# The first layer as a stream of its eight tiles, through shared PSUM banks

**Profile.** One profiled execution on the slowest core, in us unless ns is written; L12 is line 12 of the kernel. 1 busy time (PEld: TensorE's weight loads), 2 busy tenths in 40 slices (PEclk: granted clock), 3 DMA queues, 4 the chain that ended last, 5 costly groups with the idle time before them and its releaser, 6 DMA issues. The chain is left out here.

```text
span 2905.6 us, 36417 instructions
## 1 busy us (share of the span) xinstructions
PE 2338.9 (80%) x12902; PEld 1872.4 (64%) x12902; DVE 2120.5 (73%) x3492; ACT 1570.5 (54%) x3402; POOL 564.8 (19%) x368
## 2 busy tenths in 40 slices
PE   4994827958239998299999899993489889898898
PEld 4773416744127776288888688882367668677686
DVE  4446184661738885799998899997896887977875
ACT  3553325632227775288988788894433343343432
POOL 1003030030320000200000000003533433434331
PEclk8565855758669999599999899996599999999999
DMA  8000000000056562300000000001100000000002
GB/s 293 1 1 0 1 0 1 1 0 1 2 209 234 184 221 82 146 1 1 1 1 1 12 1 1 2 1 58 33 15 19 19 19 19 19 15 22 19 12 116
DMA packets 33704, 129.59 MB, mean 45 GB/s; under 512 B 5258, under 2 KB 7331, under 8 KB 28852
## 3 DMA queue, kind: packets, MB, share of 16 engines
q1 hardware_dynamic: 28916, 110.48, 10.8%
q0 software_dynamic: 4608, 16.78, 1.5%
HBM read 161.33 MB, written 40.89 MB: 70 GB/s over the span
## 5 line engine op out<-in xcount | busy, mean ns | idle before, releaser
L1715 DVE CUSTOM_DVE_ANT_0 a_probs<-psum,mask 128x1024 f32<-128x1024 f32 x256 | 310.5, 1214 | 53.1 <-PE psum L1604 53.1
L1724 DVE TENSOR_TENSOR a_PT_lo<-psum,a_PT_hi 128x512 fp32r<-128x512 f32 x512 | 328.7, 683 | 13.9 <-ACT a_PT_hi L1521 13.8
L1521 ACT ACTIVATE a_PT_hi<-psum 128x512 fp32r<-128x512 f32 x512 | 276.7, 593 | 69.7 <-PE psum L1616 69.1
L1511 ACT ACTIVATE a_probs<-a_probs,a_smin 128x1024 f32<-128x1024 f32 x256 | 294.8, 1152 | 12.9 <-DVE a_smin L1715 12.9
L1616 PE MATMUL psum<-ident,a_probs 128*128 128x128 f32 x2048 | 275.2, 277 | 11.7 <-DVE a_PT_lo L1724 11.4
L1633 PE MATMUL psum<-a_PT_hi,a_V 128*64 128x256 f32 x1024 | 277.5, 299 | 1.4 <-DVE a_PT_lo L1724 1.4
L1616 PEld LDWEIGHTS psum<-ident,a_probs 128*128 128x128 f32 x2048 | 233.4, 141 | 58.8 <-issue 27.3
L1380 DVE TENSOR_TENSOR We_lo<-We_raw,We_hi 128x2048 fp32r<-128x2048 f32 x92 | 209.9, 2292 | 59.6 <-ACT We_hi L1216 59.6
L1879 POOL TENSOR_TENSOR f_v<-f_v,f_round 128x1024 f32<-128x1024 f32 x64 | 154.2, 2409 | 469.6 <-DVE f_v L2075 469.6
L1633 PE MATMUL psum<-a_PT_lo,a_V 128*32 128x256 f32 x1024 | 235.7, 279 | 0.0
L2028 PE MATMUL psum<-f_W1T_hi,f_DT_hi 128*128 128x512 f32 x448 | 188.3, 420 | 50.6 <-DVE f_W1T_lo L2042 50.6
(11 more groups left out here) (298 smaller groups left out, 5391.0 us busy)
## 6 DMA issues: line engine op xcount, KB each, us to landing
We_raw<-in_we SPq DMA_DIRECT2D x92, 1024.0 KB
f_raw<-in_w SPq DMA_DIRECT2D x56, 256.0 KB, 2.6
e_hs<-e_slots SPq DMA_DIRECT2D x23, 512.0 KB, 3.3
e_results<-e_y SPq DMA_DIRECT2D x23, 512.0 KB, 2.7
X<-in_x SPq DMA_DIRECT2D x2, 2048.0 KB
out_x<-X SPq DMA_DIRECT2D x1, 4096.0 KB, 11.7
f_x<-out_x SPq DMA_DIRECT2D x8, 512.0 KB, 8.6
out_x<-f_x SPq DMA_DIRECT2D x8, 512.0 KB, 2.7
```

Source lines behind the costliest of these rows:

```text
L1511: act.activation(Pb[:, w % NPB, :], Pb[:, w % NPB, :], ACT.Exp, scale=-1.0, bias=smin[:, n % 2, h:h + 1], accum_out=rsum[:, n % 2, h:h + 1 ...
L1521: act.activation(PTh[j][:, 4 * half:4 * half + 4, h % 2, :], bank[4 + half].rearrange("p (c q) -> p c q", q=P), ACT.Copy).then_inc(done, 1)
L1715: dve.tensor_tensor_reduce(Pb[:, w % NPB, :], sc, mask[:, n % TB], -1.0, 3e38, ALU.add, ALU.min, smin[:, n % 2, h:h + 1]).then_inc(s_m, 1)
L1724: dve.tensor_tensor(PTl[j][:, c, h % 2, :], bank[4 + half].rearrange("p (c q) -> p c q", q=P), PTh[j][:, c, h % 2, :].bitcast(F32), ALU.su ...
```

**Timings so far.**

- time, median of 3: 2887.65 us (2884.16 to 2888.43)
- profiled execution, its time: 2907.34 us
- profiled execution, its span: 2905.6 us
- TensorE busy: 2338.9 us (80%)
- VectorE busy: 2120.5 us (73%)
- ScalarE busy: 1570.5 us (54%)
- GpSimd busy: 564.8 us (19%)
- mean granted TensorE clock: 0.851

**Task.**

```python
# B=2, l=512, H=256, C=4, RH=16, HS=16, NH=16 heads of HD=16, M=1024
qkv_in = rat_read(hidden_states, attn_read_w, ..., 3)   # einsum over C, layernorm over H
attn_out = attention(qkv_in, qkv_w, position_ids)       # causal, rope, 16 heads
hidden_states = rat_write(hidden_states, attn_out, ...)
mlp_in = rat_read(hidden_states, mlp_read_w, ..., 2)
gate = jnp.einsum('bli,oi->blo', g_in, mlp_in_w[0])
up = jnp.einsum('bli,oi->blo', u_in, mlp_in_w[1])
hidden_states = rat_write(hidden_states, jax.nn.silu(gate) * up, ...)

def rat_write(res, y, wod_w, wab_w, wab_b, du_w, du_b):
    o_d = y @ wod_w.T
    A_B = y @ wab_w.T + wab_b
    delta = softplus(o_d[..., H:] @ du_w.T + du_b)
    A_bar = exp(delta * -softplus(A_logit))
    B_bar = (A_bar - 1.0) / (A_neg - SSM_EPS) * B_proj
    return (hs * A_full + out * B_full).reshape(b, l, H * C)
```

**Patch.** The loops over phases and sequences become one loop over slots. A slot is one unit of attention (tile, head), 128 in all, and 16 slots are a tile's attention. Every other step of a tile has an offset in slots relative to the start of its attention (`STAGES`, from -27 to 54), so that in one slot an engine does its part of an attention unit and then the steps of other tiles that fall in that slot: tile n is in attention while tile n+1 is being read, and tiles n-1 to n-3 are written, read again, gated and written again. The loop runs from slot -27 to slot 166. All products outside attention take turns on three PSUM banks (5, 6, 7), with counted semaphores; attention keeps banks 0 to 4, two for scores, two for turned probabilities and one shared by outputs (two heads at a time) and the outputs turned back. The buffers of most steps hold one tile instead of four, `hid`, `kT` and `V0s` are rings of five, and `X` is loaded tile by tile. The decays (`abar`, `thb`, `ubuf`) have one buffer instead of two. ScalarE's function tables are loaded by hand: Exp of the attention, Exp and Tanh of the decays and Silu of the gate come from three tables, chosen at their place in the slots.

```diff
-        hid = r0.take("hid", [P, TB, D], F32)
-        hT_at = r0.at
-        hT = r0.take("hT", [P, TB, KD, P], F32)
-        yn_at = r0.at
-        yn = r0.take("yn", [P, TB, 3 * H], F32)
...
+        hid = r0.take("hid", [P, HR, D], F32)
+        hT0 = r0.take("hT0", [P, KD, P], F32)
+        hT1 = r0.take("hT1", [P, KD, P], F32)
+        yn = [r0.take(f"yn{s}", [P, (3 - s) * H], F32) for s in range(2)]
+        t2 = yn[0][:, 0:2 * H]
+        yst = [r0.take(f"yst{s}", [P, 3 - s, 6], F32) for s in range(2)]
+        ymv = [r0.take(f"ymv{s}", [P, 3 - s, 2], F32) for s in range(2)]
...
+        qs = r0.take("qs", [P, NH0, 4, HD0], F32R)
+        ks = r0.take("ks", [P, NH0, 4, HD0], F32R)
+        qT = r0.take("qT", [P, 2, NH0 // 2, P], F32R)
+        kT = r0.take("kT", [P, NH0 // 2, KR * P], F32R)
+        V0s = r0.take("V0s", [P, KR, NH0, 2, HD0], F32R)
...
+        STAGES = [("stats", 0, -27, 1), ("rstd", 0, -26, 1), ("norm", 0, -25, 1), ("hT", 0, -24, 2), ("y", 0, -22, 2),
+                  ("yst", 0, -21, 1), ("yrs", 0, -20, 1), ("yn", 0, -19, 1), ("ynT", 0, -18, 2), ("qkv", 0, -12, 2),
+                  ("hi", 0, -10, 1), ("lo", 0, -9, 1), ("lo2", 0, -8, 1), ("qT", 0, -6, 2), ("kT", 0, -5, 2),
+                  ("yT", 0, 24, 1), ("od", 0, 25, 1), ("dl", 0, 26, 1), ("z", 0, 27, 1), ("e1", 0, 28, 1), ("soft", 0, 29, 1),
+                  ("u", 0, 30, 1), ("decay", 0, 30, 1), ("A", 0, 31, 1), ("state", 0, 32, 1),
+                  ("hT", 1, 33, 2), ("y", 1, 35, 1), ("yst", 1, 36, 1), ("yrs", 1, 37, 1), ("yn", 1, 38, 1), ("ynT", 1, 39, 1),
+                  ("gu0", 1, 40, 2), ("gu1", 1, 42, 2), ("y2T", 1, 44, 2),
+                  ("od", 1, 45, 1), ("dl", 1, 46, 1), ("z", 1, 47, 1), ("e1", 1, 48, 1), ("soft", 1, 49, 1),
+                  ("u", 1, 50, 1), ("decay", 1, 50, 1), ("A", 1, 51, 1), ("state", 1, 52, 1), ("newx", 1, 53, 1),
+                  ("xst", 1, 54, 1)]
+        U = NT * NH0
+        START = min(off for _, _, off, _ in STAGES)
+        END = max(NH0 * (NT - 1) + max(off for _, _, off, _ in STAGES) + 1, U + 9)
+        def plan(slot):
+            for n in range(NT):
+                for name, s, off, nparts in STAGES:
+                    if NH0 * n + off == slot:
+                        for part in range(nparts):
+                            yield name, s, n, part
...
+        READERS = {"hT": 1, "y": 1, "ynT": 1, "qkv": 1, "qT": 1, "kT": 1, "yT": 1, "od": 2, "dl": 1, "z": 1, "gu0": 1, "gu1": 1,
+                   "y2T": 1}
+        SHARED = (5, 6, 7)
+        uses, written, read_, turns = {}, {b: 0 for b in SHARED}, {b: 0 for b in SHARED}, 0
+        for slot in range(START, END):
+            for name, s, n, part in plan(slot):
+                if name not in READERS:
+                    continue
+                bk = SHARED[turns % len(SHARED)]
+                turns += 1
+                written[bk] += 1
+                before = read_[bk]
+                read_[bk] += 2 if (name, part) == ("qkv", 1) else READERS[name]
+                uses[name, s, n, part] = bk, written[bk], before, read_[bk]
...
+        def writes(pe, name, s, n, part):
+            bk, _, before, _ = uses[name, s, n, part]
+            pe.wait_ge(s_read[bk], before)
+            return bank[bk], s_full[bk]
+        def reads(eng, name, s, n, part):
+            bk, count, _, _ = uses[name, s, n, part]
+            eng.wait_ge(s_full[bk], count)
+            return bank[bk], s_read[bk]
...
+            for n in range(2, NT):
+                sp.dma_start(X[:, n, :], xin[:, n, :]).then_inc(s_x[n], 16)
...
+            table = None
+            def need(name):
+                nonlocal table
+                if table != name:
+                    act.preload_act_table_set(name)
+                    table = name
+            need("exp_and_others")
...
+            def outputs(g):
+                act.wait_ge(s_pv, 2 * g + 2)
+                if g >= 2:
+                    act.wait_ge(s_ob, g - 1)
+                act.activation(OT0[g % 2][:].rearrange("p h q -> p (h q)"), bank[4][0:2 * HD0, 0:2 * P], ACT.Copy
+                               ).then_inc(s_ot, 1)
...
+            def decays(s, n, part):
+                need("exp_and_others")
+                act.wait_ge(s_m1, order[s, n] + 1)
+                act.activation(thb[:], abar[:], ACT.Tanh, scale=0.5)
+                act.activation(abar[:], abar[:], ACT.Exp, scale=-1.0).then_inc(s_A, 1)
...
+            def silu(half):
+                def does_(s, n, part):
+                    if part:
+                        return
+                    need("silu_and_others")
+                    src, done = reads(act, ("gu0", "gu1")[half], 1, n, 0)
+                    if half == 0 and n:
+                        act.wait_ge(s_hn, order[1, n - 1] + 1)
+                    act.activation(y2[:, 512 * half:512 * half + 512], src[:], ACT.Silu).then_inc(done, 1)
+                return does_
...
+            for slot in range(START, END):
+                u = slot - 5
+                if 0 <= u < U and u % 2 == 1:
+                    outputs(u // 2)
+                if 0 <= slot - 3 < U:
+                    high(slot - 3)
+                if 0 <= slot - 1 < U:
+                    probs(slot - 1)
+                if slot == -18:
+                    angles()
+                for name, s, n, part in plan(slot):
+                    if name in does:
+                        does[name](s, n, part)
...
+            def hT(s, n, part):
+                if s == 0:
+                    pe.wait_ge(s_h, n + 1)
+                else:
+                    pe.wait_ge(s_hn, order[0, n] + 1)
+                    pe.wait_ge(sm[0]["h3"], n + 1)
+                dst, done = writes(pe, "hT", s, n, part)
+                for c in range(4):
+                    kc = 4 * part + c
+                    ins = pe.transpose(dst[:, c * P:c * P + P], hid[:, n % HR, kc * P:kc * P + P], ident[:])
+                ins.then_inc(done, 1)
...
+            def scores(u):
+                n, h = divmod(u, NH0)
+                nk = (n % TB + 1) * P
+                rows = slice(64 * (h % 2), 64 * (h % 2) + 64)
+                if h == 0:
+                    for part in range(2):
+                        copied(pe, "qT", 0, n, part)
+                        copied(pe, "kT", 0, n, part)
+                if u >= 2:
+                    pe.wait_ge(s_sm, u - 1)
...
+            def pv(u):
+                n, h = divmod(u, NH0)
+                t = n % TB
+                if h == 0:
+                    copied(pe, "qkv", 0, n, 1)
+                pe.wait_ge(s_pts, u + 1)
+                if h == 1 and n:
+                    pe.wait_ge(s_ya, n)
+                if u % 2 == 0 and u:
+                    pe.wait_ge(s_ot, u // 2)
...
+            for slot in range(START, END):
+                if 0 <= slot < U:
+                    scores(slot)
+                if 0 <= slot - 3 < U:
+                    turn_probs(slot - 3)
+                u = slot - 6
+                if 0 <= u < U and u % 2 == 1:
+                    turn_back(u // 2)
+                if 0 <= slot - 4 < U:
+                    pv(slot - 4)
+                for name, s, n, part in plan(slot):
+                    if name in does:
+                        does[name](s, n, part)
...
+            def state(s, n, part):
+                i = order[s, n] + 1
+                dve.wait_ge(s_A, i)
+                dve.wait_ge(s_u, i)
+                dve.scalar_tensor_tensor(out=ubuf[:], in0=abar[:], scalar=1.0, in1=ubuf[:], op0=ALU.add, op1=ALU.mult
+                                         ).then_inc(s_w1, 1)
+                h = hid[:, n % HR].rearrange("p (i c) -> p i c", c=C)[:, :, 0:C - 1]
+                dve.tensor_tensor(h, h, abar[:].rearrange("p hs (r c) -> p (hs r) c", c=C - 1), ALU.mult).then_inc(s_v, 1)
+                dve.wait_ge(s_w1, i)
+                dve.tensor_tensor(ubuf[:], ubuf[:], thb[:], ALU.mult).then_inc(s_w2, 1)
+                dve.wait_ge(s_w2, i)
+                dve.wait_ge(s_v, i)
+                dve.tensor_tensor(h, h, ubuf[:].rearrange("p hs (r c) -> p (hs r) c", c=C - 1), ALU.add).then_inc(s_hn, 1)
...
+            for slot in range(START, END):
+                if 0 <= slot - 6 < U and (slot - 6) % NH0 == NH0 - 1:
+                    finish((slot - 6) // NH0)
+                if 0 <= slot < U:
+                    mask_min(slot)
+                if 0 <= slot - 3 < U:
+                    low_probs(slot - 3)
+                if slot == START + 2:
+                    weights()
+                if slot == START + 4:
+                    angles()
+                for name, s, n, part in plan(slot):
+                    if name in does:
+                        does[name](s, n, part)
```

More of the change, by code:

```diff
@@ new lines, in build @@
+        t2 = yn[0][:, 0:2 * H]
+        yst = [r0.take(f"yst{s}", [P, 3 - s, 6], F32) for s in range(2)]
+        ymv = [r0.take(f"ymv{s}", [P, 3 - s, 2], F32) for s in range(2)]
```

(272 more changed lines are left out.)

938 lines of the change are left out of this document (318 added, 620 removed).

**Forecast.** TensorE was taken to bound the first layer, its 257 us of idle time being what can be won; 60 + 470 + 105 + 60 = 695 us against 772, about 80 us less, gave 2808 us, range 2735 to 2885.

**After the run.** New time over old: 0.9754, so faster.

The changed kernel takes 2815.15 us (median of 4, 2813.09 to 2819.26) against 2886.89 us, a ratio of 0.9754 with a 95% interval of 0.9737 to 0.9771: 72 us less. The profiled executions differ by more, 2905.6 against 2812.1 us of span. The kernel before came out in two groups on one chip, 2884 to 2891 us at a mean granted clock of 0.856 to 0.860 and 2903 to 2904 us at 0.852 to 0.853, and its profiled execution is like the longer group, so about 20 of the 93 us between the two traces are not the change's, and in which stretch they lie is not shown.

What follows compares the result with a forecast made beforehand.

Steps and rivals of the forecast that it cites:

- forecast of about 80 us less: First layer: 695 us against 772, so about 80 us less; kernel predicted at 2808 us, faster 0.88.
- That almost no arithmetic goes, and the later stages stay: Whole kernel: the change removes almost no arithmetic, and the stages after the first layer stay as they are.
- The lead of 60 us ahead of the first attention unit: Start of first layer: the first tile must still be read ahead of slot 0, about 60 us.
- The stream of 470 us of products and 105 us of stalls: The 128 attention slots: about 470 of TensorE's 515 us lie there, 3.7 us each, plus 105 us of stalls.
- A state update: In a slot: its four operations hold VectorE for about 6 us while TensorE has 3 or 4.
- Some 64 table loads: Attention, decays and Silu alternate between ScalarE tables: some 64 loads of 1.28 us, 82 us of ScalarE.
- The tail of 60 us: End of first layer: the last tile's 39 slots after attention are a chain of short steps, about 60 us.
- The main term: First layer: one tile's serial phases go under another's attention, so TensorE's 257 us of idle time can be won.
- The way to slower: Every slot lasts as long as its busiest engine, mean 5.5 us: layer 824 us, kernel about 2940 us; slower 0.09.

**Why the forecast of about 80 us less held, and which of its terms missed.**

**The main cause: TensorE's idle time was filled with other tiles' steps.** In the traces TensorE's busy time in the first layer went from 515 to 529 us and its idle time from 263 to 157.5 us, and the layer from 778.6 to 686.6 us. With a tile's attention starting every 32 slots instead of 16, and nothing else changed in the program, busy time was 532 us, idle time 225 us, and the kernel took 2883.9 us in one run, 69 us above the changed kernel's 2815.15. So nearly all of the 72 us that were won hang on how densely tiles overlap. A part of that is not TensorE's waiting as such: VectorE was busy for 389.9 us with 32 slots and for 375.3 us in the changed kernel, because its operations on the states were shorter there, 3.9 us for a state update against 4.9; at most some 15 of the 69 us are of that kind, and how much of it is in the time was not tried apart.

**That almost no arithmetic goes, and the later stages stay**, was right: 529 against 515 us of TensorE, and 2125.5 against 2127.0 us behind the first layer. The saving of 80 us was worked out from a trace of an execution of 2907 us and taken off a median of 2888 us. Between the traces the layer lost 92 us, between the medians the kernel lost 72 us, and the forecast lies between the two.

**The lead of 60 us ahead of the first attention unit** was 47.7 us. It was scaled from the 85 us that four tiles took before. One tile alone needs 37.2 us, as the kernel with 32 slots between tiles shows, where nothing of tile 1 lies in the lead; the rest of the 85 us went to the other three tiles.

**The stream of 470 us of products and 105 us of stalls** was 530.1 us: 451.4 busy and 78.7 idle. The 105 us were 18% of the 575 us forecast for it, not nearly a quarter. Too much was put down for stalls, in which two terms were counted:

- A state update was taken to hold VectorE for 6 us, from a row of 1.73 us for one of its four operations. They took 1.33 to 1.73 us in the kernel before, 6.0 us in all, and 0.96 to 1.02 us in the changed one, 3.9 us in all. The rows of the kernel before were stretched by GpSimd, which worked on another tile's skip term and `ubuf` at the same time. When GpSimd's three skip operations were cut from 256 to 16 columns in the kernel before, three of the four operations took 0.96 us. The one of the 1.73 us row stayed at 1.83 us, beside GpSimd's 768-column product for `ubuf`, and took 0.95 us where no GpSimd operation ran beside it. The Trainium skill says so in GPSIMD Engine Reference, section Key points: GpSimd shares its SBUF interfaces with VectorE and contends with VectorE instructions that have two SBUF inputs. The traces agree, by 1.56 against 0.96 us for the product of `hid` and `abar`.
- Some 64 table loads were priced as 82 us of ScalarE that feed the stalls. There were 60, 77.0 us. With 57 of them gone, and the functions that need them replaced by plain copies, the kernel took 2816.09 us, no less than before. TensorE paused 14 us less in the slots and was busy 18 us longer at a granted clock of 0.71 instead of 0.74; whether the clock fell because of the fewer pauses or the other values is open. What TensorE really waits for in the slots is VectorE: 22.6 us for `yn`, 16.3 for `att` and 15.1 for `hid`, of 78.7.

**The tail of 60 us** was the term most off: 108.8 us. It was read as one tile's chain of short steps. That chain is 64.8 us long, from the last tile's `att` to its last statistics, in the kernel with 32 slots between tiles, where hardly anything of another tile stands behind `att`. Two things were missed. Ahead of `att` lie the way of the last attention unit through the engines and the end of tile 6's second write, 15.9 us there, so that the end was 80.7 us long. And in the changed kernel tile 6 is still being read, gated and written in those slots, and tile 5 written for the second time, and each engine goes through the slots in order. These lines of its timeline (start us, duration, engine) show it: the last tile's `att` is ready at about 599 us, and its transpose starts at 610.64, behind the first gate products of tile 6. With 32 slots it started 0.5 us after `att` did.

```profile
598.54 0.42 DVE L859 TENSOR_TENSOR att<-psum,rinv 128x256 f32<-128x256 f32 x1
...
605.09 5.71 PE L703 MATMUL psum<-ctxT,inT 128*128 128x512 f32 x8 [1.60 <-ACT inT L420]
...
610.64 0.38 PE L662 MATMUL psum<-ident,att 128*128 128x128 f32 x2
```

The two misses, 57 us too much for lead and stream and 49 us too little for the tail, cancel: 686.6 us against a forecast of 695. The sum came out well by that luck. The main term was read rightly: of 257 us of idle time well under half could be had.

**The way to slower** was that every slot lasts as long as its busiest engine, 5.5 us, a mean that no row stood behind. The slots took 530.1 / 128 = 4.1 us, with TensorE busy for 85% of them, so heavy slots did not hold up the stream in this way. What evened them out was not tried.

**What to carry to other kernels.**

When serial phases are turned into a stream of tiles, the gain is the idle time of the busiest engine less what fill, drain and uneven slots keep; here 106 of 263 us were won in the traces. Price the drain as the whole way of the last tile from its last attention unit on (80.7 us with tiles far apart), and add what the neighbouring tiles' steps put ahead of it in the engines' queues (28 us more). Check a term like a table load or a slow operation by taking it away before designing around it. Without 75 us of ScalarE's work the kernel was no faster, as TensorE paused less and its products took longer, at a lower granted clock. Without 27 us of VectorE's work in the kernel before, where phases wait for each other, the stretches behind attention were 24.7 us shorter in the traces, though the medians differ by only 5.6 us. So look at the stretch as well as at the median.

**What the runs showed of the hardware that was not expected.**

The granted TensorE clock was not the same for the same work. In the kernel before, two attention tiles of the same width stand at different clocks in one trace, 39.2 us at 0.50 and 29.7 us at 0.76, with TensorE busy nearly all the time in both. The tile ahead of each took 30.8 us at 0.50, with TensorE busy throughout. In the same kernel with GpSimd's skip operations cut it was the other way round, 28.8 us at 0.79 in the first sequence and 39.2 us at 0.50 in the second. What decides it is not shown:

```profile
132.00:171.20 39.20, 39.20 (x182) 30.29 (x182) 18.02 (x50) 18.81 (x52) 0.00 (x0) 0.50 0.00 1
...
522.00:551.70 29.70, 29.42 (x184) 22.12 (x184) 17.44 (x51) 18.50 (x52) 0.00 (x0) 0.76 0.01 2
```

Of the two levels, 0.50 is 1.2 GHz throughout and 0.76 a stretch in part at 2.4. A difference of this kind, 9.5 us for one tile, is of the size of what the runs without table loads and with less GpSimd work were to measure.

Switching tables of ScalarE costs the load and nothing beside it in these traces: the lines below show the load starting 0.02 us after the operation ahead of it, and the next one starting 0.02 us after its end, and ScalarE was idle for 1.8 us in all ahead of the 60 loads. The Trainium skill's page ScalarE: Activation LUTs, section What ACT_TABLE_LOAD costs, has 1283 ns for the load, which is what all 60 took, and a further 1380 ns of drain, which these lines do not show; the measurement decides here.

```profile
130.02 0.54 ACT L453 ACTIVATE Pb<-Pb,smin 128x256 f32<-128x256 f32 x1
...
130.42 0.23 ACT L453 ACTIVATION_READ_ACCUMULATOR Pb<-Pb,smin 128x1 f32 x1
...
130.67 1.28 ACT L377 ACT_TABLE_LOAD   x1
...
131.97 0.84 ACT L511 ACTIVATE thb<-abar 128x768 f32<-128x768 f32 x1
```
